# Graph attention aggregation: column sums of the weights split over accumulating DMA, VectorE and TensorE

### What is the reference?

```python
mask = (adj > 0).astype(x.dtype)                     # 4096 x 4096
for h in range(8):
    feats = x @ kernels[h]                           # 4096 x 64
    a_s = feats @ attn_self[h]
    a_n = feats @ attn_neigh[h]
    diff = a_s[:, None] - a_n[None, :]
    dense = jnp.exp(-(diff * diff)) * mask
    dense = dense / (dense.sum(axis=1, keepdims=True) + EPS)
    outs.append(dense @ feats + biases[h])
...
```

### What does the change do?

In the first 28 blocks the accumulating DMA still adds heads 2 and 3 of even blocks, but of odd blocks head 3 alone. Head 2 of the odd blocks 1 to 29 is added by VectorE into the place of `partial` that this frees. The first such add of a part takes blocks 1 and 3 together, so there are 14 of them in a part, each right after the mask of the next even block. TensorE's sums are as before except that head 2 of block 29 is left to VectorE, which moves one turn of four sums from block 29 to the end of the part. ScalarE waits for VectorE's add too before it reuses a slot.

```diff
-    DMA_HEADS = (2, 3)
+    DMA_HEADS = (2, 3), (3,)
     DMA_ENDS = BLOCKS - 4
+    DVE_HEAD = 2
+    DVE_ENDS = BLOCKS - 2
...
+        def dve_adds(g):
+
+            q, k = divmod(g, BLOCKS)
+            taken = min((k + 1) // 2, DVE_ENDS // 2)
+            return (DVE_ENDS // 2 - 1) * q + (max(taken - 1, 1) if taken else 0)
+
         def on_tensor(k):
 
-            return [a for a in range(GH) if a not in DMA_HEADS or k >= DMA_ENDS]
+            return [a for a in range(GH) if not (k < DMA_ENDS and a in DMA_HEADS[k % 2])
+                    and not (k < DVE_ENDS and k % 2 and a == DVE_HEAD)]
...
-            waiting += [(BLOCKS + i, a) for i in range(2) for a in DMA_HEADS]
+            waiting += [(BLOCKS + i, a) for i in range(2) for a in DMA_HEADS[i]]
+            waiting += [(BLOCKS + 2, DVE_HEAD)]
...
+                heads = slice(DMA_HEADS[k % 2][0], GH)
+                total = partial[:, k % 2, DMA_HEADS[k % 2][0] - 2:, :]
...
-                pool.dma_start(partial[:, k % 2, :, :], w[:, g % WS, DMA_HEADS[0]:DMA_HEADS[0] + len(DMA_HEADS), :],
-                               accum_op=ALU.add).then_inc(dma_added[k % 2], 16)
+                pool.dma_start(total, w[:, g % WS, heads, :], accum_op=ALU.add).then_inc(dma_added[k % 2], 16)
...
                     act.wait_ge(dma_added[g % 2], dma_adds(g - WS))
+                    act.wait_ge(dve_added, dve_adds(g - WS))
...
+            def add(g):
+
+                q, k = divmod(g, BLOCKS)
+                total = partial[:, 1, DVE_HEAD - 2, :]
+                dve.wait_ge(masked, g + 1)
+                if k == 3:
+                    if q:
+                        dve.wait_ge(w_used, BLOCKS * q)
+                    dve.tensor_tensor(total, w[:, (g - 2) % WS, DVE_HEAD, :], w[:, g % WS, DVE_HEAD, :], ALU.add
+                                      ).then_inc(dve_added, 1)
+                    return
+                dve.wait_ge(dve_added, dve_adds(g) - 1)
+                dve.tensor_tensor(total, total, w[:, g % WS, DVE_HEAD, :], ALU.add).then_inc(dve_added, 1)
...
                 q, k = g // BLOCKS - 1, g % BLOCKS
+                if k % 2 == 0 and 4 <= k <= DVE_ENDS:
+                    add(g - 1)
...
-                        if block_of >= BLOCKS:
+                        if block_of == BLOCKS + 2:
+                            pe.wait_ge(dve_added, dve_adds(g))
+                            source = partial[:, 1, DVE_HEAD - 2, :]
+                        elif block_of >= BLOCKS:
```

More of the change, by code:

```diff
@@ L874, in aggregate @@
         back = sb("back", [P, GH])
-        partial = sb("partial", [P, 2, len(DMA_HEADS), MC])
+        partial = sb("partial", [P, 2, 2, MC])
         bias = sb("bias", [P, HEADS * F])
@@ L888, in aggregate @@
         back_ready = sem("back_ready")
+        dve_added = sem("dve_added")
         dma_added = [sem("dma_added0"), sem("dma_added1")]
@@ L951, in add @@
                         pool.wait_ge(w_used, BLOCKS * q)
-                    pool.dma_start(partial[:, k, :, :], w[:, g % WS, DMA_HEADS[0]:DMA_HEADS[0] + len(DMA_HEADS), :]
-                                   ).then_inc(dma_added[k], 16)
+                    pool.dma_start(total, w[:, g % WS, heads, :]).then_inc(dma_added[k], 16)
                     return
                 pool.wait_ge(dma_added[k % 2], dma_adds(g) - 16)
-                pool.dma_start(partial[:, k % 2, :, :], w[:, g % WS, DMA_HEADS[0]:DMA_HEADS[0] + len(DMA_HEADS), :],
-                               accum_op=ALU.add).then_inc(dma_added[k % 2], 16)
+                pool.dma_start(total, w[:, g % WS, heads, :], accum_op=ALU.add).then_inc(dma_added[k % 2], 16)
             for q in range(PARTS):
@@ L1093, in gather @@
                     for c, (block_of, a) in enumerate(four):
-                        if block_of >= BLOCKS:
+                        if block_of == BLOCKS + 2:
+                            pe.wait_ge(dve_added, dve_adds(g))
+                            source = partial[:, 1, DVE_HEAD - 2, :]
+                        elif block_of >= BLOCKS:
                             pe.wait_ge(dma_added[block_of - BLOCKS], dma_adds(g))
-                            source = partial[:, block_of - BLOCKS, a - DMA_HEADS[0], :]
+                            source = partial[:, block_of - BLOCKS, a - 2, :]
                         else:
```

### What does the profiler show before the change?

How to read it: one execution, slowest core, us unless ns; L and a number is a source line. 1 busy time by engine, 2 the same in 40 slices (tenths; PEclk the granted TensorE clock), 3 DMA queues, 4 the chain that set the end, 5 groups by cost and what they waited for, 6 DMA issues and landing times. The chain is left out here.

```text
span 3639.5 us, 46736 instructions
## 1 busy us (share of the span) xinstructions
PE 3309.4 (91%) x17580; PEld 1291.4 (35%) x17580; DVE 2044.9 (56%) x2588; ACT 1558.7 (43%) x1705; POOL 567.8 (16%) x694
## 2 busy tenths in 40 slices
PE   5888999999999999999674999999899999999987
PEld 2443555555555555554332222222222222222222
DVE  5883222222233332323477777777777777777776
ACT  2331111111111111112234676666666666666665
POOL 1220000000000000000133222222222222222222
PEclk8999999999999999999897999999999999999999
DMA  2222222222222221221112999999999999999998
GB/s 81 70 71 93 64 64 63 63 63 63 63 63 63 66 65 65 63 64 34 54 50 62 227 240 235 234 236 237 235 239 240 233 241 237 240 237 235 237 234 189
DMA packets 181819, 511.10 MB, mean 140 GB/s; under 512 B 17024, under 2 KB 17024, under 8 KB 181696
## 3 DMA queue, kind: packets, MB, share of 16 engines
q0 software_dynamic: 76880, 277.12, 36.7%
q1 hardware_dynamic: 104816, 232.29, 19.7%
HBM read 249.30 MB, written 25.17 MB: 75 GB/s over the span
## 5 line engine op out<-in xcount | busy, mean ns | idle before, releaser
L1011 DVE SCALAR_TENSOR_TENSOR w_w<-w_adj,w_w 128x2048 f32<-128x2048 f32 x512 | 1163.3, 2289 | 281.1 <-ACT w_w L985 276.7
L985 ACT ACTIVATE w_w<-w_psD,neg_unit 128x1024 f32<-128x1024 f32 x1024 | 1085.2, 1111 | 505.2 <-PE w_psD L1074 297.5
L1088 PE MATMUL w_psO<-w_w,feats 128*64 128x512 f32 x4096 | 1004.8, 612 | 0.0
L589 PE MATMUL a_psS<-hT_hi,a_gT 128*128 128x512 f16 x2048 | 652.3, 380 | 11.3 <-DMA a_gT<-g_dram 11.3
L623 ACT ACTIVATE a_pT_hi<-a_psT 128x512 f16<-128x512 f32 x256 | 152.7, 597 | 1036.3 <-PE a_psT L580 1036.3
L956 POOL DMA_DIRECT2D w_partial<-w_w x416 | 356.5, 857 | 1138.3 <-DMA w_partial<-w_w 944.7
L1088 PEld LDWEIGHTS w_psO<-w_w,feats 128*64 128x64 f32 x4096 | 250.7, 137 | 403.9 <-issue 385.5
L656 DVE CUSTOM_DVE_ANT_0 a_scores<-a_psS,a_adj,a_row_scale 128x512 f32<-128x512 f32 x256 | 192.2, 751 | 354.4 <-PE a_psS L589 341.7
L589 PE MATMUL a_psS<-hT_lo,a_gT 128*128 128x512 f16 x1024 | 389.4, 380 | 0.0
L600 PE MATMUL a_psU<-v_hi,a_pT_lo 128*128 128x512 f16 x1024 | 388.9, 380 | 0.0
L600 PE MATMUL a_psU<-v_lo,a_pT_hi 128*128 128x512 f16 x1024 | 388.7, 380 | 0.0
(11 more groups left out here) (170 smaller groups left out, 2101.9 us busy)
## 6 DMA issues: line engine op xcount, KB each, us to landing
w_partial<-w_w POOLq DMA_DIRECT2D x448, 512.0 KB, 6.4
w_adj<-adjT SPq DMA_DIRECT2D x256, 512.0 KB, 6.0
a_adj<-adj SPq DMA_DIRECT2D x128, 512.0 KB, 3.6
q_xin<-x SPq DMA_DIRECT2D x32, 256.0 KB, 2.6
g_dram<-q_gT POOLq DMA_DIRECT2D x32, 256.0 KB, 2.3
a_gT<-g_dram SPq DMA_DIRECT2D x32, 256.0 KB, 3.6
a_x_in<-x POOLq DMA_DIRECT2D x32, 256.0 KB, 2.9
x_dram<-a_x_out POOLq DMA_DIRECT2D x32, 256.0 KB, 2.3
```

The costliest lines, as they stand in the source:

```text
L589: mm = pe.matmul(psS[c % 2][:, :], gT[:, b.parity, g, t * P:(t + 1) * P], res[hT][:, t, c * TPC:(c + 1) * TPC, :], start=(i == 0), stop=(i ...
L985: act.activation(w[:, slot, 2 * i:2 * i + 2, :], psD[i][:, :].rearrange("p (a m) -> p a m", a=2), ACT.Exp, scale=res["neg_unit"][:, :]).th ...
L1011: dve.scalar_tensor_tensor(out=w[:, slot, :, :], in0=adj[:, pair % AS, g % 2, :].unsqueeze(1).broadcast_to([P, GH, MC]), scalar=0.0, in1=w ...
L1088: mm = pe.matmul(psO[pair][F * i:F * i + F, :], feats[:, k, F * head:F * head + F], w[:, slot, 2 * pair + i, :], start=(k == 0), stop=(k = ...
```

### What were the times without the change?

| What | Value |
|---|---|
| Time, median of 3 executions | 3647.37 us (3643.22 to 3654.42) |
| Profiled execution, its own time | 3641.02 us |
| Span of the profiled execution | 3639.5 us |
| PE busy over the span | 3309.4 us (91%) |
| DVE busy over the span | 2044.9 us (56%) |
| ACT busy over the span | 1558.7 us (43%) |
| POOL busy over the span | 567.8 us (16%) |
| Share of `w_partial<-w_w` DMAs in the chain that ended last | 26% |
| 512 KB DMAs `w_partial<-w_w` | 448, median 6.4 us from issue to landing |
| Stretch 2400 to 2900 us: PE, DVE, ACT busy | 458.01, 380.40, 339.51 us |
| The same stretch: granted TensorE clock, DMA busy share | 0.99, 1.02 |

### What was predicted before the run?

The prediction took TensorE and ScalarE to bound a part early and accumulating DMAs late. From 3647.37 us, 64 us gained over 16 parts less some 5 us for TensorE's moved sums gave 3588 us, between 3560 and 3630.

### Faster or slower?

New time over old: 0.9749, so faster.

The changed kernel takes 3554.97 us (median of 4, 3552.24 to 3556.92) against 3645.3 us, a ratio of 0.9749 with a 95% interval of 0.9728 to 0.9769. The gain is 90 us; the forecast was 59, from the 3647.37 us known then. The spans of the profiled executions are 3552.7 and 3639.5 us, 86.8 us apart.

What follows compares the result with a forecast made beforehand.

Steps and rivals of the forecast that it cites:

- Late waits, early pace: Aggregate stage: TensorE and ScalarE pace a part early (5.89 us per two blocks), lagging accumulating DMAs late (24.6 us per seven).
- the condition named: Accumulating DMAs: if a pair of blocks' adds takes less than 5.89 us, the lag never reaches eight blocks.
- A part gains about 4.0 us: Late in each part: seven blocks take 20.6 us in place of 24.6, so 16 parts gain 64 us.
- TensorE's moved turn of sums, some 5 us: End of each part: one turn of sums moved there costs some tenths of a microsecond, some 5 us in all.
- VectorE has room: VectorE: adds of 0.61 us, 137 us of work, make 5.19 us per pair, under 5.89, nearly all off the path.
- the rival by which the masks would be delayed: VectorE without room: adds cost 8.5 us a part against 4.0 gained, 72 us overall, about 3719 us; slower given 9%.
- less traffic: Accumulating DMAs: a quarter of the bytes goes, odd blocks' adds shrink from 512 to 256 KB, leaving queues to even blocks.

### Why the forecast had the right cause and too small a gain

**The main cause.** Before, the chain of accumulating DMAs set the length of each of the 16 parts (32 blocks each) of the `aggregate` stage. There are two running totals, so two adds are in flight at once. The first two adds of a part are issued when TensorE has summed the totals of the part before, each later one waits for the landing of the add two blocks earlier, and TensorE cannot close the part before the last has landed. In the trace 402 of the 416 adds that wait for another are issued within 0.6 us of its landing, from the start of a part to its end. The chain of waits in the kernel before, at the end of a part (start, us, what), and the first issue of the same part on GpSimd's timeline:

```profile
2898.21 5.77 DMA w_partial<-w_w
2903.98 0.02 issue
2904.00 0.02 POOLq L955
2904.02 0.49 issue
2904.51 6.62 DMA w_partial<-w_w
2911.13 0.04 issue
2911.17 1.08 PE w_psR L1101 x4
```

```profile
2811.55 1.09 POOL L952 DMA_DIRECT2D w_partial<-w_w  x2 [6.02 <-DVE w_w L1011]
```

From the first issue at 2811.55 to the last landing at 2911.13 are 99.6 us, and 1.1 us of sums and the turnaround follow: that is the part's 101.3 us. TensorE with ScalarE needs only about 96.5 us. The adds were some 5% too slow, and the change made them some 10% faster: a link of the chain takes about 5.7 + 0.5 us from issue to the next issue where it took 6.4 + 0.5. In the changed kernel the last add of the part from 2668.94 to 2765.52 us is issued at 2751.24 us, 14.3 us before the part's closing copy, and lands in about 6. The first and the last issue of that part on GpSimd's timeline:

```profile
2669.47 1.10 POOL L965 DMA_DIRECT2D w_partial<-w_w  x2 [11.01 <-DVE w_w L1023]
...
2751.24 0.86 POOL L968 DMA_DIRECT2D w_partial<-w_w  x1 [0.94 <-DMA w_partial<-w_w]
```

Over all parts, the chain from first issue to last landing takes 94.8 to 103.1 us before and 84.5 to 90.3 us after. What stays is TensorE's pace, 96.58 us in part after part. ScalarE's first and last closing copies, before and then after:

```profile
2094.83 0.60 ACT L995 ACTIVATE w_outT<-w_psR 128x512 f32<-128x512 f32 x1 [0.78 <-PE w_psR L1101]
...
3623.28 0.60 ACT L995 ACTIVATE w_outT<-w_psR 128x512 f32<-128x512 f32 x1 [1.28 <-PE w_psR L1101]
```

```profile
2089.46 0.60 ACT L1007 ACTIVATE w_outT<-w_psR 128x512 f32<-128x512 f32 x1 [1.40 <-PE w_psR L1132]
...
3536.51 0.60 ACT L1007 ACTIVATE w_outT<-w_psR 128x512 f32<-128x512 f32 x1 [2.12 <-PE w_psR L1132]
```

(3623.28 - 2094.83) / 15 = 101.90 us before and (3536.51 - 2089.46) / 15 = 96.47 us after differ by 5.43 us; 16 of them make up the 86.8 us by which the profiled spans differ. With the old bytes put back into the changed kernel, and VectorE's adds and TensorE's new order kept, it took 3642.64 us, 0.9993 of the old time.

**Late waits, early pace: right, but not by the condition named.** The forecast said that TensorE and ScalarE bound a part early and the adds late, and that relief of the adds brings the late blocks down to the early pace. The first 21 steps of a part take 61.64 us in both kernels, and the gain lies behind them. The forecast made this depend on a pair of blocks' adds taking less than the 5.89 us of the early pace. They did not get there: a link of the chain, which is one pair's worth, still takes about 5.7 + 0.5 = 6.2 us. The waits went even so, because a part issues adds for only 28 of its 32 blocks: 14 links of 6.2 us are 87 us, well inside 96.58, so the lag grows by some 14 x 0.3 = 4 us, less than two blocks, and is made up at the end of each part. That part of the success was luck.

**"A part gains about 4.0 us": this step failed.** The term was mis-sized. It took seven blocks of one part, 24.6 us against 20.6 at the early pace, for the whole loss. Those seven blocks did gain 3.73 us. But the same part lost another 0.95 us in its last blocks, where TensorE waits for the last add to land; and that part, at 101.26 us from copy to copy, was 0.64 us shorter than the mean. The measured gain per part is 5.4 us and not 4.0, which is 23 us more over 16 parts. Together with 5 us taken off for TensorE's order, that put the forecast at 3588 and the lower bound at 3560 us, with 3555 measured. The mean distance between two closing copies, set against the undisturbed rhythm, gives 87 us and so about 3560. That rhythm is known only from the changed kernel; in the kernel before, the shortest distance, 97.1 us, comes nearest and would have given 4.8 us a part. The rest to 90 us is that the profiled execution of the kernel before, at 3641.02 us, was one of its faster ones.

**TensorE's moved turn of sums, some 5 us: right in size, but not isolated.** With the old order of sums and the adds relieved in another way (three running totals in place of two, or half the loads of the adjacency matrix `adj` left out), the parts took 96.2 us and at times 96.5, a mean of (3533.17 - 2089.79) / 15 = 96.23 us with three totals; with the new order 96.47. The 0.24 us make 4 us over 16 parts; the median times, 3552.94 and 3554.97 us, differ by 2. The order is the likely cause, but no run changed it alone while TensorE set the pace.

**VectorE has room: right.** The forecast put its add at 0.61 us, half of an add twice as wide; it takes 0.683. An add of a single column still takes 0.152 us, so that much does not halve with the width. The Trainium skill, "VectorE: DVE Perf Modes", section "The TRN2 errata — SBUF-src ops pay a fixed extra latency per instruction", gives 691 ns for an fp32 tensor_tensor add of 512 columns, and this trace, at 683 ns, agrees within about 1%. A pair of blocks needs 2 x 2.285 + 0.683 = 5.25 us of VectorE in a rhythm of 5.89. With 13 of the 14 adds of each part shrunk to one column the kernel took 3555.75 us against 3554.97: the adds cost nothing that shows. So the rival by which the masks would be delayed, at 3719 us, did not come about.

**Why less traffic helped: only partly as told.** The forecast spoke of bytes. Bytes are one of three ways to the same end: half the loads of adj with the adds untouched gave 3552.44 us, and a third add in flight with no byte less gave 3552.94 us. An add's landing time grows with what else is in flight: 6.4 us with two adds in flight, 5.8 with two and half the loads of adj, 9.2 with three. But it does not fall in step: with one running total, so one add in flight, it was still 5.1 us, and the kernel took 4525.99 us. So a part of an add's time is not shared with other adds, and two in flight left at least 6% of the transfer rate unused (236 against 251 GB/s with three). As the adds missed TensorE's pace by only some 5%, each way alone closes the gap and none can bring more. With head 2 taken out of the DMA adds of only 7 blocks of a part (the change takes it out of 14), and the kernel before left as it was otherwise, the time was 3566.39 us: 78 of the 90 us for half of the relief.

What stays open is what an accumulating DMA does in the time that it does not share with other adds; no run here takes it apart.

### What carries over to other kernels?

Where a chain of transfers and an engine run side by side and meet once in each period, price a relief by the mean period against the undisturbed rhythm of the other side, over many periods, and not by one slow stretch. Ask whether the whole chain fits into a period, and not whether each link keeps up. The gain is capped by that other side: find by how many per cent the chain is too slow, and the smallest relief beyond it brings nearly everything. Here one more running total, with no work for VectorE, removed the same wait; it was timed without TensorE's sum of that total.

### What did the runs show of the hardware that was not expected?

- A DMA busy share of 1.02 did not mean that no more could be carried: with a third add in flight the share was 1.03, and the rate went from 236 to 251 GB/s, at which TensorE set the pace.
- An accumulating DMA of 512 KB within SBUF took 4.52 us at the shortest link shown, 5.1 in the median, with nothing else of its kind in flight, where a plain copy of the same size took 2.90. The Trainium skill, "DMA: Bandwidth & Descriptors", section "Anatomy of one DMA — SWDGE (gpsimd) path", fits one DMA issued from GpSimd as 2.0 us plus its bytes at 436 GB/s; that makes 3.2 us as an estimate, near the plain copy and 1.3 us below the accumulating one.
- Halving an add's bytes beside one of 512 KB did not make it land sooner than its neighbour: 5.8 us for 256 KB and 5.6 us for 512 KB in the changed kernel, where both were 512 KB and 6.4 us before.
